# Key norms of one more sequence made in the quantised network, and an earlier turn of the queries in a cross attention

**Profile.** One profiled execution on the slowest core, in us unless ns is written; L12 is line 12 of the kernel. 1 busy time (PEld: TensorE's weight loads), 2 busy tenths in 40 slices (PEclk: granted clock), 3 DMA queues, 4 the chain that ended last, 5 costly groups with the idle time before them and its releaser, 6 DMA issues. The chain is left out here.

```text
span 4605.9 us, 77430 instructions
## 1 busy us (share of the span) xinstructions
PE 4071.2 (88%) x26947; PEld 2892.1 (63%) x26947; DVE 2931.9 (64%) x5335; ACT 2627.2 (57%) x5477; POOL 1155.4 (25%) x783
## 2 busy tenths in 40 slices
PE   7749999999976699567999999999999999999798
PEld 4435555555534486224777777777778777788644
DVE  4457777777745324775666666666666667666575
ACT  4427777777764424434666666666666666666200
POOL 0035655556513403571000012111111112100000
PEclk9959999999998899768999999999999999999799
DMA  0000000000003387200000000000000000000000
GB/s 25 21 8 8 9 9 9 9 9 9 2 18 148 109 268 262 69 0 15 1 15 1 8 8 1 15 1 16 1 1 15 1 15 1 1 1 1 8 0 18
DMA packets 89089, 130.80 MB, mean 28 GB/s; under 512 B 11848, under 2 KB 77680, under 8 KB 87408
## 3 DMA queue, kind: packets, MB, share of 16 engines
q1 hardware_dynamic: 79536, 101.13, 6.9%
q0 software_dynamic: 9216, 25.18, 1.7%
HBM read 93.24 MB, written 33.03 MB: 27 GB/s over the span
## 5 line engine op out<-in xcount | busy, mean ns | idle before, releaser
L2600 PE MATMUL xb_pS<-xb_qe,xbw_eT 128*128 128x256 f32 x3328 | 845.9, 384 | 35.0 <-ACT xb_qe L2454 29.4
L2668 PEld LDWEIGHTS xb_pV<-xb_eK,xb_sc 128*128 128x128 f32 x6656 | 777.2, 192 | 57.0 <-issue 31.1
L2668 PE MATMUL xb_pV<-xb_eK,xb_sc 128*128 128x129 f32 x6656 | 783.2, 276 | 8.3 <-ACT xb_sc L2525 4.6
L2475 ACT ACTIVATE xb_sc<-xb_pS,xbw_rk 128x256 f32<-128x256 f32 x1536 | 639.1, 472 | 217.8 <-PE xb_pS L2600 200.7
L2600 PEld LDWEIGHTS xb_pS<-xb_qe,xbw_eT 128*128 128x128 f32 x3328 | 589.5, 192 | 143.7 <-issue 39.8
L2421 DVE TENSOR_TENSOR xb_sc<-xb_sc,xb_pM 128x1664 f32<-128x1664 f32 x256 | 471.7, 1884 | 125.7 <-PE xb_pM L2689 124.7
L1077 ACT ACTIVATE xa_probs<-xa_pS 128x512 f32<-128x512 f32 x832 | 453.4, 598 | 71.9 <-PE xa_pS L1201 54.7
L2525 ACT ACTIVATE xb_sc<-xb_sc 128x1664 f32<-128x1664 f32 x256 | 407.3, 1591 | 30.0 <-DVE xb_sc L2421 30.0
L2363 DVE TENSOR_TENSOR xb_most<-xb_most,xb_sc 128x768 f32<-128x768 f32 x256 | 244.8, 956 | 209.7 <-ACT xb_sc L2475 207.3
L842 DVE TENSOR_REDUCE xa_mpart<-xa_pA 128x1 f32<-128x1024 f32 x256 | 313.3, 1224 | 99.2 <-PE xa_pA L1174 96.4
L1212 PE MATMUL xa_pY<-xa_probs,xa_va 128*32 128x256 f32 x3584 | 282.1, 393 | 0.4 <-ACT xa_probs L1077 0.4
(11 more groups left out here) (495 smaller groups left out, 7109.2 us busy)
## 6 DMA issues: line engine op xcount, KB each, us to landing
exp_wa<-in_moe_w13T SPq DMA_DIRECT2D x64, 352.0 KB, 4.5
expert_in<-route_zeros SPq DMA_DIRECT2D x4, 2048.0 KB, 20.4
exp_xs<-expert_in SPq DMA_DIRECT2D x64, 128.0 KB, 3.6
expert_out<-exp_yo SPq DMA_DIRECT2D x64, 128.0 KB, 3.7
xbw_eT<-in_ctxT SPq DMA_DIRECT2D x8, 800.5 KB, 4.3
xa_eT<-in_ctxT SPq DMA_DIRECT2D x8, 792.5 KB, 4.1
xb_eK<-in_ctx_rows SPq DMA_DIRECT2D x8, 768.0 KB
exp_wb<-in_moe_w2T SPq DMA_DIRECT2D x64, 88.0 KB
```

Of the source, the lines that this page charges most:

```text
L2475: ins = nc.scalar.activation(dst, src, ACT.Copy, scale=r)
L2600: last = pe.matmul(pS[:, at_, (kt % 2) * S:(kt % 2) * S + S], eT[:, epar, kt * P:kt * P + P], qe[:, par, :], start=True, stop=True)
L2668: last = pe.matmul(pV[:, t, 0:HD + 1], sc[:, sp_, kt, t * P:(t + 1) * P], eK[:, par, kt, 0:HD + 1], start=kt == 0, stop=kt == KT - 1)
```

**Starting point.**

| | us |
|---|---|
| time, median of 3 (4591.84 to 4598.69) | 4597.4 |
| the profiled execution's own time | 4607.6 |
| its span | 4605.9 |
| TensorE busy in the span | 4071.2 (88%) |
| VectorE busy | 2931.9 (64%) |
| ScalarE busy | 2627.2 (57%) |
| cross attention's key products (L2584), 520 instructions | 265.7 |
| their squares with the queries' (L2460), 324 instructions | 193.1 |
| wait of TensorE before the scores (L2600) in all | 35.0 |

**Computes.**

```python
def _L1_attn_ref(x, w_gate, g_gate, w_down, g_down):        # the quantised network
    y = bitlinear(x, w_gate, g_gate)          # rmsnorm, rows to 8 bits, weights to -1, 0, 1
    gate, v = jnp.split(y, 2, axis=-1)
    return bitlinear(gate * jax.nn.sigmoid(gate) * v, w_down, g_down)

def _L1_xattn_ref(hidden_states, encoder_hidden_states, Wq, Wk, Wv, Wo, gq, gk):
    ...
    q = rmsnorm((hidden_states @ Wq).reshape(B, Sq, H, D), gq)
    k = rmsnorm((encoder_hidden_states @ Wk).reshape(B, Skv, H, D), gk)
    v = (encoder_hidden_states @ Wv).reshape(B, Skv, H, D)
    scores = jnp.einsum('bqhd,bkhd->bhqk', q, k) * scale
    attn = jax.nn.softmax(scores, axis=-1)
    out = jnp.einsum('bhqk,bkhd->bqhd', attn, v).reshape(B, Sq, H * D)
    return out @ Wo
```

**Change tried.** The fourth sequence's context is loaded into the buffer that held the third's, and its 52 units are made in the quantised network: 20 ahead of its first tile and two in each of the 16 tiles, by TensorE and by ScalarE, which squares and sums in one instruction for each head. TensorE's and ScalarE's loops over the tiles are written out. VectorE makes the reciprocal roots in the third step of the first sequence. `EARLY` goes from 2 to 3, so that the third sequence makes no key units. Steps without key units (but for step 1 of a sequence) take another order: `queries_T` ahead of the second half of `weighted`, `queries_e` behind it, and, where the step has no query unit either, the transposes of the maximum in the next step, behind its first scores.

```diff
+        def units(n, part):
+            return range(AHEAD + 2 * n + part, AHEAD + 2 * n + part + 1)
+        AHEAD = 52 - 2 * NT
+        def bank(u):
+            return pY[:, u % 4, :] if u < AHEAD and u % 4 < 3 else pN[:, :]
...
             def _(act):
+                def sums(us):
+                    for u in us:
+                        act.wait_ge(unit_filled, u + 1)
+                        if u > 1:
+                            act.wait_ge(unit_summed, u - 1)
+                        for j in range(4):
+                            at = u // 4 * w.H + 4 * (u % 4) + j
+                            last = nc.scalar.activation(junk[:, u % 2, j, :], bank(u)[:, j * P:(j + 1) * P], ACT.Square, accum_out=w.kss[:, at:at + 1])
+                        last.then_inc(unit_summed, 1)
...
+                sums(range(AHEAD))
                 rows_T(0, 0)
...
                     if not final(n, 2):
                         rows_T(n + 2, a)
+                    sums(units(n, 0))
                     act.wait_ge(hqT_psum, n + 1)
...
+                    sums(units(n, 1))
...
             def _(pe):
+                def project(us):
+                    for u in us:
+                        if u == 0:
+                            pe.wait_ge(w.eX_landed, 32)
+                        elif u > AHEAD:
+                            pe.wait_ge(unit_summed, u)
+                        elif u > 3:
+                            pe.wait_ge(unit_summed, u - 3)
+                        t, g = u // 4, u % 4
+                        pe.matmul(bank(u), w.eX[:, t * P:t * P + P], w.wk[:, g * 512:(g + 1) * 512], start=True, stop=True).then_inc(unit_filled, 1)
...
+                project(range(AHEAD))
+                pe.wait_ge(wq_ready, 1)
+                pe.wait_ge(unit_summed, AHEAD)
                 rows_T(0, 0)
...
                         rows_T(n + 2, a)
+                    project(units(n, 0))
                     pe.wait_ge(hq_ready, n + 1)
...
                     ins.then_inc(hqT_psum, 1)
+                    project(units(n, 1))
                     pe.wait_ge(hqT_ready, n + 1)
...
-    EARLY = 2
+    EARLY = 3
...
+    def short(b, h, more):
+        return (early(b) or not more or h >= KT) and not (h == 1 and more)
+    def late_max(b, h, more):
+        return short(b, h, more) and "Q" not in order(b, h, more)
...
+                        if h == 2 and isinstance(b, int) and b == 0:
+                            chain.link(nc.vector.tensor_scalar(w.kss[:, :], w.kss[:, :], HD * EPS, None, ALU.add))
+                            rsqrt(nc, chain, rk[:, w.slot(3), :, :].rearrange("p t h -> p (t h)"), w.kss[:, :], kroom[:, :])
+                            nc.vector.tensor_copy(kroom[:, 0:1], kroom[:, 1:2]).then_inc(rk3_ready, 1)
...
+                        if short(b, h, more):
+                            if more or h < H - 2:
+                                columns(qT[:, :], pQ[:, 0, :], q_event(b, h, "T", more), gg[:, 0:1])
+                                columns(qe[:, sp_, :], pQ[:, 1, :], q_event(b, h, "E", more))
+                            scores(6)
+                            queries(h)
+                            continue
...
+                        if h and late_max(b, h - 1, more):
+                            max_T(n)
                         pair(1)
...
+                        if short(b, h, more):
+                            if more or h < H - 2:
+                                queries_T(n + 2, sp_, q_event(b, h, "T", more))
+                            weighted(1)
+                            if more or h < H - 2:
+                                queries_e((h + 2) % H, q_event(b, h, "E", more))
+                            pair(6)
+                            queries(h)
+                            if ahead and not late_max(b, h, more):
+                                max_T(n + 1)
+                            continue
                         keys("K1")
                         weighted(1)
                         pair(6)
...
```

More of the change, by code:

```diff
@@ L1847, in load, with bit_mlp @@
         sp.dma_start(self.g2[:, :], gd.rearrange("(a n) -> a n", a=1).to_broadcast([P, self.g2.shape[1]])).then_inc(self.landed, 16)
-def bit_mlp(nc, k, bw):
+def bit_mlp(nc, k, bw, w):
     wg, wd, g1, g2, weights = bw.wg, bw.wd, bw.g1, bw.g2, bw.landed
@@ L1873, in bit_mlp @@
         pX, pH, pZ = s.ps("pX", [P, 512]), s.ps("pH", [P, 512]), s.ps("pZ", [P, 2, 512])
+        pN, junk = s.ps("pN", [P, 512]), s.sb("junk", [P, 2, 4, P])
+        unit_filled, unit_summed = s.sem("unit_filled", "unit_summed")
+        def units(n, part):
[3 more added lines that the diff above has]
+            return pY[:, u % 4, :] if u < AHEAD and u % 4 < 3 else pN[:, :]
         (wsum_ready, wsum_psum, wq_ready, xq_ready, xqT_psum, xqT_ready, y_psum,
@@ L1949, in _ @@
                 chain.link(nc.vector.memset(wd[last_rows:P, IC - 1, :], 0.0))
-                for m, w in ((0, wg), (1, wd)):
-                    chain.link(nc.vector.tensor_reduce(wsum[:, m:m + 1], w[:, :, :], AX.XY, ALU.add, apply_absolute_value=True))
+                for m, wide in ((0, wg), (1, wd)):
+                    chain.link(nc.vector.tensor_reduce(wsum[:, m:m + 1], wide[:, :, :], AX.XY, ALU.add, apply_absolute_value=True))
                 nc.vector.tensor_scalar(wsum[:, :], wsum[:, :], 1.0, None, ALU.mult).then_inc(wsum_ready, 1)
@@ L1956, in _ @@
                 chain.link(nc.vector.reciprocal(scale[:, :], mean[:, :]))
[L1957 to L1960, removed]
+                for m, (wide, wq) in enumerate(((wg, wgq), (wd, wdq))):
+                    chain.link(nc.vector.tensor_scalar(wide[:, :, :], wide[:, :, :], scale[:, m:m + 1], MAGIC, ALU.mult, ALU.add))
+                    chain.link(nc.vector.tensor_scalar(wide[:, :, :], wide[:, :, :], MAGIC, 1.0, ALU.subtract, ALU.min))
+                    last = nc.vector.tensor_scalar(wq[:, :, :], wide[:, :, :], -1.0, None, ALU.max)
                     chain.link(last)
@@ L2054, in step @@
                     nc.scalar.activation(hqT[0:iw[-1], a, IC - 1, :], pHb[0:iw[-1], (IC - 1) * P:IC * P], ACT.Copy).then_inc(hqT_ready, 1)
-                tiles(act, step)
+                    sums(units(n, 1))
+                for n in range(NT):
+                    step(n, n % 2)
             @block.tensor
@@ L2061, in _ @@
                 pe.matmul(pZ[:, 1, 0:2], k.ones[:, :], wsum[:, :], start=True, stop=True).then_inc(wsum_psum, 1)
-                pe.wait_ge(wq_ready, 1)
                 def rows_T(n, a):
@@ L2078, in up @@
                     for lo in range(0, N, 512):
-                        w = min(512, N - lo)
+                        size = min(512, N - lo)
                         for c_ in range(DC):
-                            ins = pe.matmul(pYf[:, lo:lo + w], xqT[:, a, c_, :], wgq[:, c_, lo:lo + w], start=c_ == 0, stop=c_ == DC - 1)
+                            ins = pe.matmul(pYf[:, lo:lo + size], xqT[:, a, c_, :], wgq[:, c_, lo:lo + size], start=c_ == 0, stop=c_ == DC - 1)
                     ins.then_inc(y_psum, 1)
+                project(range(AHEAD))
+                pe.wait_ge(wq_ready, 1)
+                pe.wait_ge(unit_summed, AHEAD)
                 rows_T(0, 0)
@@ L2100, in step @@
                     ins.then_inc(z_psum, 1)
-                tiles(pe, step)
+                for n in range(NT):
+                    step(n, n % 2)
 class CrossWeights:
@@ L2139, in load @@
         sp.dma_start(self.eT[:, 1, 0:self.SK], ctxT[1, :, :]).then_inc(self.eT_landed[1], 16)
+        sp.dma_start(self.eX[:, 0:self.SK], ctxT[3, :, :]).then_inc(self.eX_landed, 16)
         sp.dma_start(self.wvT[:, :, :].rearrange("p h n -> p (h n)"), wvTd).then_inc(self.wvo_landed, 16)
@@ L2231, in cross_attention_1 @@
         eK_landed = s.sem("eK_landed0", "eK_landed1")
+        kroom, rk3_ready = s.sb("kroom", [P, KT * H]), s.sem("rk3_ready")
         pMb = pM[:, 0, :].bitcast(BF16)
@@ L2236, in sequences @@
         def sequences(eng, steps):
-            steps(0, 0, True)
-            steps(1, 1, True)
+            for b in range(EARLY):
+                steps(b, b % 2, True)
             with eng.Fori(1, B // 2 - 1) as j:
-                steps(2 * j, 0, True)
                 steps(2 * j + 1, 1, True)
-            steps(B - 2, 0, True)
+                steps(2 * j + 2, 0, True)
             steps(B - 1, 1, False)
@@ L2504, in scores @@
                                     at_, count = bank(f"S{i}")
+                                    if h == H - 1 and i == 0 and isinstance(b, int) and b == 2:
+                                        act.wait_ge(rk3_ready, 1)
                                     if h == H - 1 and i == 0 and not early(b):
                                         act.wait_ge(rk_ready, b * KT + (1 - EARLY) * KT)
-                                    at_b = (b if early(b) else 2 + par) + (h == H - 1)
+                                    at_b = (b if early(b) else 4 + par) + (h == H - 1)
```

(15 more changed lines are left out.)

**After the run.** Faster: a run takes 0.86% less time than it did.

| | before | after |
|---|---|---|
| time, median, us | 4594.0 | 4556.4 |
| ratio, 95% interval | | 0.9914 (0.9902 to 0.9927) |
| first sequence, from the attention's first instruction on VectorE to the add at its end, us | 309.7 | 300.1 |
| second sequence, add to add, us | 257.3 | 243.5 |
| third | 280.8 | 243.8 |

What follows compares the result with a forecast made beforehand. In the second cross attention TensorE, working in order, was taken as close to the bound, its waits lengthening steps. Terms -23.6 - 36 + 24 + 2 = -34 us took 4597.4 to 4563 us, range 4528 to 4592.

Steps and rivals of the forecast that it cites:

- The third sequence without its key units: Second cross attention: the third sequence loses its 52 key units and comes down to the second's length, 23.6 us less.
- The new order: Cross attention: 73 of 128 steps turn their queries sooner, saving 0.5 us a step, 36 us in all.
- a new wait, for the maximum or for the exponentials: Steps in the new order: a wait on TensorE would eat about half of the 1.13 us saved on queries.
- The quantised network: Its 16 tiles take 32 of the 52 units, two each: about 1.5 us more a tile, 24 us in all.
- The 20 units ahead: Before the quantised network's tiles, while VectorE quantises weights and TensorE and ScalarE idle: should cost nothing.
- The reciprocal roots: Reciprocal roots of the new norms, on VectorE: add some 2 us once.

**Why the total came out right, and two of its terms did not.**

The main cause of the 37.6 us (42.9 in a repeat) is the new order of the steps without key units, a step being one head of one sequence. Put into the kernel before by itself, it gave 4547.2 us against 4597.3, 50.1 us faster, with 61 such steps; the fourth sequence's key norms moved into the quantised network by themselves made the kernel 18.5 us slower. The forecast of 4563 us, 34 us faster, was near the 4556.4 us measured in part by luck: two of its errors had opposite signs, the order giving 25 us more than its term and the quantised network costing 14 us more.

- *The third sequence without its key units, 23.6 us.* Right: with the norms moved alone the sequence went from 280.8 to 257.3 us, the length of the one that never had such units.
- *The new order, 0.5 us in each of 73 steps, 36 us.* Too small. Between the kernel with the norms alone (4615.7 us) and the changed one (4554.3) it is worth 61 us, 0.84 us a step on average (the last two of the 73 have no queries to turn). The failed step of the argument is that a new wait, for the maximum or for the exponentials, would eat about half of the 1.13 us that TensorE waited for a head's queries. In the last sequence the maximum's transposes behind the next head's first scores wait only 0.19 us; put back at the step's end they wait 1.58 us, and the kernel is 29.5 us slower. So the later place is no cost that comes with the earlier queries; it carries about half of the gain. In the last sequence TensorE's idle time before three groups tells it (line, instructions, busy, mean ns, idle time before them), before and then after:

```profile
L2600 PE MATMUL xb_pS<-xb_qe,xbw_eT 128*128 128x256 f32 x371 | 92.6, 383 | 4.6 <-ACT xb_qe L2454 4.6
...
L2595 PE MATMUL xb_pQ<-xb_qT,xbw_wkT 128*128 128x256 f32 x28 | 9.8, 431 | 11.2 <-ACT xb_qT L2454 11.2
...
L2607 PE MATMUL xb_pM<-keep_ident_bf,xb_mx 128*128 128x128 bf16 x30 | 4.3, 224 | 1.6 <-DVE xb_mx L2368 1.6
```

```profile
L2661 PE MATMUL xb_pS<-xb_qe,xbw_eT 128*128 128x256 f32 x373 | 94.5, 385 | 0.6
...
L2656 PE MATMUL xb_pQ<-xb_qT,xbw_wkT 128*128 128x256 f32 x28 | 8.4, 380 | 0.0
...
L2668 PE MATMUL xb_pM<-keep_ident_bf,xb_mx 128*128 128x128 bf16 x30 | 4.3, 224 | 3.3 <-DVE xb_mx L2421 3.3
```

  The waits for the turned and the projected queries go from 11.2 + 4.6 = 15.8 us to 0.6, the one for the maximum from 1.6 to 3.3, and the one for the exponentials stays (2.5 and 2.7, ahead of the weighted sum). All of TensorE's idle time in the sequence (its length less its busy time) falls from 22.0 to 10.2 us: of the 15.2 us taken off the two waits 3.4 came back, about a fifth and not half, and the sequence is 10.1 us shorter. In steps with a query unit the gain is larger: the last three steps of the sixth sequence, all of that kind and the only ones in the new order, account for its fall from 280.9 to 277.9 us, 1.0 us each on average.
- *The quantised network, 1.5 us a tile, 24 us.* Too small. A tile went from 7.55 to 9.96 us, 2.4 more, and the stage from 164.7 to 202.9 us, 38 more. The place was named rightly, ScalarE's squares of the second unit right ahead of the square of the next hidden rows; the size was taken from the 1.0 us of squares and some delay. What was sized too small is that delay. ScalarE also waits there for the second unit's product, 0.9 us on average and up to 1.44, as the product takes 1.1 us at a granted clock of 1.00 and 2.1 us at 0.50 and, with one bank for both units, starts only when the first unit's squares have emptied it. In one tile, whose rows were ready at 2022.21, the copies ahead of the rows' square also came only after the first unit's squares, at 2023.18. With the second unit's squares moved behind the rows' square, and nothing else, a tile took 7.95 us and the kernel 4520.6 us; with the squares left in place and a quarter of each product (three heads in four left without norms), 8.03 us and 4523.8. The granted clock over the tiles was 0.83 in the first of these two and 0.63 in the second, against 0.75 in the changed kernel, so a higher clock is not what took the loss away. The Trainium skill's page Perfetto Trace Analysis, in its section Tensor Engine Instruction (MATMUL, LD_WEIGHTS), calls the queues of ScalarE, VectorE and GpSimd strict FIFO. The trace agrees: that tile's square of its rows, ready to run at 2022.21, started at 2026.48, behind squares that nothing in the tile needed, and ScalarE was idle for 1.44 us of that time.
- *The 20 units ahead, free.* Right: from the first weight sum to the first tile's hidden rows on GpSimd it took 39.0 us before and after (1928.2 to 1967.2, and 1915.7 to 1954.7).
- *The reciprocal roots, 2 us once.* Right: with the norms moved alone, the 16 steps of the first sequence, in the third of which they are made, took 1.9 us more. That sequence as a whole took 3.0 us more; the other 1.1 us lie ahead of the roots, and their cause stays open.

The sum of what was measured: 38 for the network, 3 for the first sequence, -23.5 for the key units and -61 for the order make -43.5 us, against -42.9 in the repeat. The -61 is the difference of two kernels' times; in their profiles the eight sequences together are 60.6 us shorter with the new order, and the 50.1 us of the order put in alone, over its 61 steps, come to 60 us over 73.

**What to carry to other kernels.**

Work moved to an idle engine was not free here, as it entered that engine's queue ahead of an instruction of a chain: ask what the engine will wait for there, not only how long the new work takes. When a change has several parts, price each wait that is taken off a step by itself and look for what can cover the next one; here a second reordering turned a wait of 1.58 us into one of 0.19. A total that comes out right does not show that its terms were: one run for each part does.

**What the runs showed of the hardware.**

The same key product of 512 columns, two instructions a unit, is recorded at a mean of 592 ns an instruction in the cross attention, at a granted clock of 1.00 (2906 to 3183 us), and of 899 ns over the 74 that go to one bank, pN, in the quantised network. From its first start to its last end a unit's product took 2.08 us at 2023.36, at a granted clock of 0.50, the level of 1.2 GHz, and 1.13 us at 2034.18, at 1.00, the level of 2.4 GHz. The mean granted clock over the tiles was 0.67 before and 0.75 with the units added; with a quarter of the products it was 0.63, and with the squares behind the rows' square 0.83. Over the tiles after the change:

```profile
1955.00:2104.00 149.00, 100.54 (x345) 42.08 (x350) 90.62 (x234) 72.92 (x320) 86.98 (x98) 0.75 0.00 1
```

The columns are the stretch, its length, the busy time of TensorE, its weight loads, VectorE, ScalarE and GpSimd with their instructions, the granted clock, the DMA share and GB/s. VectorE is busy for 61% of it, where it was for 84% before (94.72 of 113.00 us): it is not short of work but waits in the chain.
